# Routed experts as eight loops in line, with the nine tile numbers loaded once per block

## The chip, the cores and the metric

The kernel runs on one core of one Trainium2 chip. The metric is the device time of one execution in microseconds (us), here the median of three runs. TensorE is called PE in the profile (its weight loads PEld), VectorE DVE, ScalarE ACT, GpSimd POOL and SyncE SP; a name with a q behind it (PEldq) is the sequencer of that engine, which handles register loads, branches and waits.

## What is computed

The reference is a four-layer decoder on 1024 tokens of width 256 (two batches of 512). Each layer adds a cross attention over 1024 context rows per batch and then a feed-forward part, both on layer-normed input. The feed-forward parts of layers 0, 2 and 3 are mixtures of eight experts, and only these are touched here:

```python
# layer 0: two experts of eight per token, gated, one shared down projection
for e in range(E):
    h = jnp.einsum('btd,hd->bth', x, W1[e]) + b1[e]
    a, b = jnp.split(h, 2, axis=-1)
    eo = jnp.einsum('bth,dh->btd', a * jax.nn.sigmoid(b), Wo) + bo
    out = out + eo * comb[..., e:e + 1]

# layer 2: one expert per token (argmax), relu
h = jax.nn.relu(jnp.einsum('td,edf->etf', xs, W1) + b1[:, None, :])
y = jnp.einsum('etf,efd->etd', h, W2) + b2[:, None, :]
out = y[rs, jnp.arange(rs.shape[0])]

# layer 3: two experts of eight per token, each _swiglu with inner width 938, beside a shared expert
for e in range(E):
    y = _swiglu(x, experts_gate_up[e], experts_down[e])
    out = out + cw[..., e:e + 1] * y
```

## The kernel before

The kernel computes only the experts that a token has chosen. A routing stage (`route`) works out the choices, sorts the tokens by expert into slots, and gives each expert whole tiles of 128 slots. It leaves nine whole numbers in the tile `tile_start`: expert `e` owns the tiles `tile_start[e]` to `tile_start[e + 1]`. How many tiles an expert has is known only on the device, so each engine must read these numbers into its registers and loop over the tiles.

`routed_experts` is called for layers 0, 2 and 3 (names `L0f`, `L2f`, `L3f`). In this run's data there are 20, 13 and 20 tiles. Each call opens a block in which the five engines run their own programs, with a barrier at either end:

- POOL scatters the token rows to their slots in DRAM with indirect transfers (in `L3f` that has been done earlier), later waits for all stored results and gathers them back per token.
- SP loads the weights of the first experts (`load_sorted`, `load_weights`, line 1740 and below), then the sorted tokens `sorted_x` (line 1766), and then goes through the experts: it stores each finished tile (line 1823) and, behind an expert's last tile, loads the weights of the expert that takes over its buffer. There are `group` weight buffers: two in `L0f` and `L2f`, four in `L3f`.
- PE begins, in `L0f` and `L2f`, with projections of a later layer's keys or values (`kv.project`, line 2069); it has them there to fill the time until the sorted tokens arrive. ACT copies them out to four stages and stores them to DRAM (`kv.take`); in `L0f` DVE takes some of them. Then PE transposes the sorted tokens (line 1862), ACT and DVE copy the transposed tokens out (lines 1903 and 1934), and then the experts follow: per tile the up products (line 1877), the activation on ACT and DVE, the down products (line 1885), and the copy to `sorted_x` on DVE (line 1954). In `L0f` and `L2f` more projections follow the experts.
- In `L3f` there are no projections: the transposes are the first work of PE in the block.

The order of the experts is a loop over groups. On each of PE, ACT, DVE and SP a device loop `Fori(0, E // group)` runs `over_group`, four times in `L0f` and `L2f` and twice in `L3f` (SP's last round is written behind its loop). At the start of a round the engine reads the round's `group + 1` tile numbers, then come the experts of that round, each with its own loop over tiles:

```python
starts = [eng.value_load(tile_start[0:1, bass.ds(e + c, 1)], min_val=0, max_val=NT)
          for c in range(group + 1)]
```

So an engine does 3 loads in each of four rounds (`L0f`, `L2f`), or 5 in each of two (`L3f`). A `value_load` is a TENSOR_LOAD of one number from SBUF, a register operation, a range assertion, and with an address in a register one register operation more. The wait for an expert's weights (`weights_loaded`) compares a semaphore with a number worked out from the round in a register, and bumps a spare semaphore behind it.

Of the kernel before, what the change touches and what calls it, by code (L numbers as in the profile page):

```python
# [38 lines left out]
E = 8  # L39
# [92 lines left out]
def build(nc, a, out):  # L132
    ctx = ExitStack()
    with ctx:
# [52 lines left out]
        spare = sem("spare")  # L187
# [1512 lines left out]
        def routed_experts(name, kind, tiles, hid, choices, own_down=True, bo=False, shared_expert=None,  # L1700
# [18 lines left out]
            with outer:  # L1719
# [75 lines left out]

                def over_group(eng, e, before, body, after=None):

                    starts = [eng.value_load(tile_start[0:1, bass.ds(e + c, 1)], min_val=0, max_val=NT)
                              for c in range(group + 1)]
                    for c in range(group):  # L1800
                        if before:
                            before(c)
                        with eng.Fori(starts[c], starts[c + 1]) as g:
                            body(g, c)
                        if after:
                            after(c)

                def weights_loaded(eng, i):

                    def wait(c):  # L1810
                        eng.wait_ge(w_loaded[c], i * (16 * loads) + 16 * loads)
                        eng.sem_inc(spare, 1)
                    return wait
# [5 lines left out]
                @block.sync  # L1819
                def _(sp):  # L1820
                    def store(g, c):
                        sp.wait_ge(y_taken, g + 2)
                        sp.dma_start(result_by_slot[bass.ds(g * P, P), :],  # L1823
                                     y[:, bass.ds(g, 1), :].rearrange("p a d -> p (a d)")).then_inc(y_stored, 16)

                    if not shared_expert:
                        load_sorted(sp)
                    for c in range(GROUP, group):
                        load_weights(sp, c, c)
                    with sp.Fori(0, E // group - 1) as i:  # L1830
                        over_group(sp, group * i, None, store, lambda c: load_weights(sp, group * i + (c + group), c))
                    over_group(sp, E - group, None, store)
                    if kv:
                        for i in range(STAGES):
                            sp.wait_ge(kv.stored[i], 16 * (kv.cuts[6] // STAGES))
# [14 lines left out]
                @block.tensor  # L1850
                def _(pe):
                    if kv:
                        kv.project(pe, kv.cuts[4], kv.cuts[5])
# [35 lines left out]

                    with pe.Fori(0, E // group) as i:  # L1890
                        over_group(pe, group * i, weights_loaded(pe, i), tile)
                    if kv:
                        kv.project(pe, kv.cuts[5], kv.cuts[6])

                @block.scalar
                def _(act):
                    if kv:
                        if kv.second:
                            kv.high_second(act)
                        kv.take(act, kv.cuts[4], kv.cuts[5])  # L1900
# [20 lines left out]

                    with act.Fori(0, E // group) as i:
                        over_group(act, group * i, weights_loaded(act, i) if biased else None, tile)
                    if kv:
                        kv.take(act, kv.cuts[5], kv.cuts[6])

                @block.vector
                def _(dve):
                    if kv and kv.second:
                        kv.low_second(dve)  # L1930
                        kv.take_second(dve)
# [24 lines left out]

                    with dve.Fori(0, E // group) as i:
                        over_group(dve, group * i, weights_loaded(dve, i) if biased else None, tile)
                    if bo:
# [419 lines left out]
```

## Time and profile before

| | |
|---|---|
| median of 3 runs | 2334.26 us (2333.29 to 2335.37) |
| the profiled execution, its own time | 2335.36 us |
| its span, first to last instruction | 2333.6 us |
| PE busy, share of the span | 2066.2 us, 89% |
| PEld, DVE, ACT, POOL busy | 67%, 53%, 42%, 14% |
| mean granted clock of TensorE | 0.944 |
| DMA, mean over the span | 64 GB/s |
| routed block of layer 0, head / tiles | 595.5 to 644.0 / 644.0 to 763.5 us |
| routed block of layer 2, head / tiles | 1435.0 to 1468.2 / 1468.2 to 1512.0 us |
| routed block of layer 3, head / tiles | 2073.0 to 2085.6 / 2085.6 to 2304.0 us |

The span is the time of the profiled instructions, and the execution's own time is 1.8 us longer. PE is the engine to follow: it is busy nearly everywhere, so the times at which it stands idle are what a change of control flow can add or take. Register loads and branches aren't counted as busy, so they show up as idle time of the engine, put down to "issue" when no semaphore or transfer explains it. The granted clock is a share of full speed; 1.00 is 2.4 GHz and 0.50 is 1.2 GHz.

### The profile page before, as it was taken

To read this page: it belongs to the slowest core of one execution; us is meant where nothing else is said; L and a number is where in the kernel's file an instruction comes from. 1 tells how busy PE (TensorE), PEld (TensorE's weight loads), DVE (VectorE), ACT (ScalarE), POOL (GpSimd) and SP (SyncE) were. 2 spreads that over 40 slices of the span, in tenths; PEclk is the share of its full clock that TensorE was granted. 3 is DMA by queue.
4 is the path that set the end of the run, shared out by engine and by line. 5 is a ranking of instruction groups with operands and counts; after the bars stand their busy time and mean duration, and the time that the engine had idled before them with its cause. 6 is when DMAs were issued, how large, how long until landed. Compare 5 with 4: busy or idle time off the path is not lost. (4 is left out here: it accounts for less than half of the span.)

```text
span 2333.6 us, 41028 instructions
## 1 busy us (share of the span) xinstructions
PE 2066.2 (89%) x14282; PEld 1574.9 (67%) x14283; DVE 1247.5 (53%) x2342; ACT 975.7 (42%) x1778; POOL 322.6 (14%) x360
## 2 busy tenths in 40 slices
PE   5999999999799696689999968759999999889994
PEld 3777777776688465556666646646767776779994
DVE  5555565555322465577777763145666766631111
ACT  3555445544332223356565642235565665211110
POOL 1111111111200200001110001021222221020002
PEclk9999999999999898889999988879999999899997
DMA  2400000002712710100000006331111110242311
GB/s 71 135 11 10 10 10 10 2 10 110 259 57 92 260 61 3 49 9 2 11 2 8 3 31 200 108 128 56 43 52 40 49 49 14 97 172 78 118 63 61
DMA packets 92721, 149.16 MB, mean 64 GB/s; under 512 B 11562, under 2 KB 68786, under 8 KB 88370
## 3 DMA queue, kind: packets, MB, share of 16 engines
q1 hardware_dynamic: 64984, 116.59, 14.9%
q10 hardware_dynamic: 23808, 20.98, 2.6%
q0 software_dynamic: 3840, 10.49, 1.4%
q8 instruction: 45, 0.74, 0.1%
q14 instruction: 44, 0.36, 0.1%
HBM read 103.33 MB, written 44.70 MB: 63 GB/s over the span
## 5 line engine op out<-in xcount | busy, mean ns | idle before, releaser
L763 PE MATMUL psum<-ident,L_prob 128*128 128x128 f32 x3136 | 426.1, 279 | 43.5 <-ACT L_probT L980 35.9
L763 PEld LDWEIGHTS psum<-ident,L_prob 128*128 128x128 f32 x3136 | 353.3, 142 | 156.3 <-ACT L_prob L914 76.3
L1040 DVE TENSOR_REDUCE L_negmax<-psum 128x1 f32<-128x1024 f32 x256 | 301.6, 1220 | 257.5 <-PE psum L718 257.5
L914 ACT ACTIVATE L_prob<-psum,L_negmax 128x1024 f32<-128x1024 f32 x256 | 283.6, 1112 | 285.3 <-DVE L_negmax L1040 285.3
L733 PE MATMUL psum<-L_probT,L_V 128*64 128x256 f32 (+2 forms) x3200 | 349.4, 389 | 5.1 <-ACT L_probT L980 5.1
L718 PE MATMUL psum<-L_K,L_Q 64*128 64x512 f32 (+1 forms) x2048 | 296.6, 418 | 15.1 <-ACT L_prob L914 7.8
L1188 DVE COPY L_probT<-psum 128x512 f32<-128x512 f32 x392 | 252.5, 685 | 74.7 <-PE psum L763 68.4
L733 PEld LDWEIGHTS psum<-L_probT,L_V 128*64 128x64 f32 (+2 forms) x3200 | 188.3, 131 | 137.1 <-issue 67.6
L980 ACT COPY L_probT<-psum 128x512 f32<-128x512 f32 x392 | 210.5, 585 | 138.3 <-PE psum L763 136.5
L718 PEld LDWEIGHTS psum<-L_K,L_Q 64*128 64x128 f32 (+1 forms) x2048 | 182.2, 188 | 78.3 <-issue 35.0
L914 ACT ACTIVATE L_prob<-L_prob,L_negmax 128x1024 f32<-128x1024 f32 x128 | 147.6, 1153 | 157.7 <-DVE L_negmax L1060 157.6
L1056 DVE CUSTOM_DVE_ANT_0 L_prob<-psum,L_mbias 128x1024 f32<-128x1024 f32 x128 | 156.7, 1224 | 42.3 <-PE psum L718 33.7
L1247 POOL TENSOR_TENSOR L_K<-L_k_raw,L_K 128x512 fp32r<-128x512 f32 x80 | 103.7, 1296 | 400.3 <-ACT L_K L906 400.1
L1877 PE MATMUL psum<-L3f_sortedT,L3f_up_sb 128*118 x1280 | 146.7, 277 | 7.6 <-issue 7.6
L1877 PEld LDWEIGHTS psum<-L3f_sortedT,L3f_up_sb 128*118 128x118 f32 x1280 | 146.0, 186 | 9.3 <-issue 8.2
L1229 POOL COPY L_rexp<-L_recip 128x256 f32<-128x256 f32 x84 | 34.3, 409 | 531.1 <-DVE L_recip L1117 522.2
L1912 ACT ACTIVATE L3f_gate<-psum 118x512 f32<-118x512 f32 x40 | 23.9, 597 | 191.4 <-PE psum L1877 191.4
L674 PE MATMUL psum<-L_wqkv,ctxT 128*128 128x128 f32 x768 | 98.6, 283 | 4.5 <-DVE L_V L1101 2.9
L674 PEld LDWEIGHTS psum<-L_wqkv,ctxT 128*128 128x128 f32 x768 | 92.4, 197 | 8.5 <-DVE L_V L1101 3.4
L1944 DVE TENSOR_TENSOR L3f_hidden<-psum,L3f_gate 118x512 f32<-118x512 f32 x40 | 27.7, 692 | 126.7 <-PE psum L1877 126.7
L1877 PE MATMUL psum<-L0f_sortedT,L0f_up_sb 128*128 x640 | 79.0, 284 | 10.8 <-issue 10.8
L1877 PEld LDWEIGHTS psum<-L0f_sortedT,L0f_up_sb 128*128 128x128 f32 x640 | 78.2, 200 | 13.1 <-issue 12.3
(353 smaller groups left out, 2724.3 us busy)
## 6 DMA issues: line engine op xcount, KB each, us to landing
L3f_up_sb<-in_L3f_up SPq DMA_DIRECT2D x8, 1888.0 KB
k_ahead<-ahead_stage ACTq DMA_DIRECT2D x32, 256.0 KB, 3.7
L0f_up_sb<-in_L0f_up SPq DMA_DIRECT2D x8, 1024.0 KB
v_ahead<-values_stage ACTq DMA_DIRECT2D x32, 256.0 KB, 3.4
L_k_raw<-k_ahead SPq DMA_DIRECT2D x16, 512.0 KB, 3.5
L_V<-v_ahead SPq DMA_DIRECT2D x16, 512.0 KB, 3.3
L_mraw<-in_L_mask SPq DMA_DIRECT2D x2, 2048.0 KB, 16.4
ctxT<-in_L3f_down SPq DMA_DIRECT2D x4, 944.0 KB
```

What stands on the lines that cost most here:

```text
L674: last = nc.tensor.matmul(FB[:, i * cols:(i + 1) * cols], ctxT[:, kt, b * SK + t * P:b * SK + (t + 1) * P], wqkv[:, kt, 2 * cols:3 * cols] ...
L718: last = nc.tensor.matmul(S[two][n][:, :], Q[r, b, i, t * P:(t + 1) * P], K[r, b, j, n * N:(n + 1) * N], start=(m == 0), stop=(m == len(pr ...
L733: last = nc.tensor.matmul(o, V[:, b, kt, (h * rows if ncc == 1 else c * P): ((h + 1) * rows if ncc == 1 else (c + 1) * P)], probT[:, hf, h ...
L763: last = nc.tensor.transpose(TR[i][:, j * P:(j + 1) * P], prob[:, s % att.probs, kt * P:(kt + 1) * P], ident[:])
L914: nc.scalar.activation(prob[:, s % att.probs, :], src, ACT.Exp, bias=negmax[:, s:s + 1], accum_out=sums[:, s:s + 1]).then_inc(prob_ready, 1)
L980: nc.scalar.copy(probT[:, hf, h, 4 * i:4 * i + 4, q * P:(q + 1) * P], TR[i][:, :].rearrange("p (k q) -> p k q", q=P)).then_inc(evacuated[i ...
L1040: nc.vector.tensor_reduce(negmax[:, s:s + 1], SPAN[s % 2], AX_X, ALU.max, negate=True).then_inc(max_ready, 1)
L1056: nc.vector.tensor_tensor_reduce(masked[:, s % att.probs, :], src, mb, 1.0, -3e38, ALU.add, ALU.max, top[:, s:s + 1]).then_inc(dve_chain, 1)
L1188: nc.vector.tensor_copy(probT[:, hf, h, 4 * i:4 * i + 4, q * P:(q + 1) * P], TR[i][:, :].rearrange("p (k q) -> p k q", q=P)).then_inc(evac ...
L1229: nc.gpsimd.tensor_copy(rexp[:], recip[:].unsqueeze(3).to_broadcast([P, 2, nh, rows])).then_inc(rsum_ready, 1)
L1247: ins = nc.gpsimd.tensor_tensor(K[:, b, 1, cut], k_raw[:, cut], K[:, b, 0, cut], ALU.subtract)
L1877: last = nc.tensor.matmul(dst[m][:, t, :], up[c][:, hf * half + t, k, m, :], sortedT[:, k, bass.ds(g * P, P)], start=(k == 0), stop=(k == ...
```

## The change

The loop over groups is gone. Each engine reads all nine tile numbers of the block into registers with constant addresses, and the eight experts stand in line, each with its own loop over tiles; the buffer is `e % group`. PE, ACT and DVE do the nine loads at the head of their program in the block; SP does them where its loop began, behind its first weight and token loads. The waits for weights compare with constants, and the spare bump behind them is gone. POOL is as before.

```diff
@@ -1793,23 +1793,24 @@
                 added = shared("ex_added")
                 block = outer.enter_context(nc.Block())
 
-                def over_group(eng, e, before, body, after=None):
-
-                    starts = [eng.value_load(tile_start[0:1, bass.ds(e + c, 1)], min_val=0, max_val=NT)
-                              for c in range(group + 1)]
-                    for c in range(group):
+                def tile_starts(eng):
+
+                    return [eng.value_load(tile_start[0:1, e:e + 1], min_val=0, max_val=NT) for e in range(E + 1)]
+
+                def over_experts(eng, starts, before, body, after=None):
+
+                    for e in range(E):
                         if before:
-                            before(c)
-                        with eng.Fori(starts[c], starts[c + 1]) as g:
-                            body(g, c)
+                            before(e)
+                        with eng.Fori(starts[e], starts[e + 1]) as g:
+                            body(g, e % group)
                         if after:
-                            after(c)
-
-                def weights_loaded(eng, i):
-
-                    def wait(c):
-                        eng.wait_ge(w_loaded[c], i * (16 * loads) + 16 * loads)
-                        eng.sem_inc(spare, 1)
+                            after(e)
+
+                def weights_loaded(eng):
+
+                    def wait(e):
+                        eng.wait_ge(w_loaded[e % group], 16 * loads * (e // group + 1))
                     return wait
 
                 def up_banks(hf):
@@ -1827,9 +1828,11 @@
                         load_sorted(sp)
                     for c in range(GROUP, group):
                         load_weights(sp, c, c)
-                    with sp.Fori(0, E // group - 1) as i:
-                        over_group(sp, group * i, None, store, lambda c: load_weights(sp, group * i + (c + group), c))
-                    over_group(sp, E - group, None, store)
+
+                    def next_weights(e):
+                        if e + group < E:
+                            load_weights(sp, e + group, e % group)
+                    over_experts(sp, tile_starts(sp), None, store, next_weights)
                     if kv:
                         for i in range(STAGES):
                             sp.wait_ge(kv.stored[i], 16 * (kv.cuts[6] // STAGES))
@@ -1849,6 +1852,7 @@
 
                 @block.tensor
                 def _(pe):
+                    starts = tile_starts(pe)
                     if kv:
                         kv.project(pe, kv.cuts[4], kv.cuts[5])
                     for n in range(NT // 4):
@@ -1887,13 +1891,13 @@
                                                         start=(t == 0), stop=(t == tiles - 1))
                         last.then_inc(down_ready, 1)
 
-                    with pe.Fori(0, E // group) as i:
-                        over_group(pe, group * i, weights_loaded(pe, i), tile)
+                    over_experts(pe, starts, weights_loaded(pe), tile)
                     if kv:
                         kv.project(pe, kv.cuts[5], kv.cuts[6])
 
                 @block.scalar
                 def _(act):
+                    starts = tile_starts(act)
                     if kv:
                         if kv.second:
                             kv.high_second(act)
@@ -1919,13 +1923,13 @@
                             if kind != "silu":
                                 last.then_inc(hidden_ready if kind == "relu" else gate_ready, 1)
 
-                    with act.Fori(0, E // group) as i:
-                        over_group(act, group * i, weights_loaded(act, i) if biased else None, tile)
+                    over_experts(act, starts, weights_loaded(act) if biased else None, tile)
                     if kv:
                         kv.take(act, kv.cuts[5], kv.cuts[6])
 
                 @block.vector
                 def _(dve):
+                    starts = tile_starts(dve)
                     if kv and kv.second:
                         kv.low_second(dve)
                         kv.take_second(dve)
@@ -1954,8 +1958,7 @@
                         nc.vector.tensor_copy(y[:, bass.ds(g, 1), :].rearrange("p a d -> p (a d)"),
                                               bank[4][:, 0:D]).then_inc(y_taken, 1)
 
-                    with dve.Fori(0, E // group) as i:
-                        over_group(dve, group * i, weights_loaded(dve, i) if biased else None, tile)
+                    over_experts(dve, starts, weights_loaded(dve) if biased else None, tile)
                     if bo:
                         dve.wait_ge(fixed_loaded, 32)
                         for j in range(TT):
```

What that does to PE's order in the block of `L0f` (`keys_w_high` and `ctx_high` are operands of the projections, `L0f_sorted_x` the sorted tokens, `L0f_up_sb` the expert weights). At the head of the block, before:

```order
L1495 UNCONDITIONAL_BRANCH
L1850 UNCONDITIONAL_BRANCH
L2069 MATMUL psum<-ctx_high,keys_w_high 128x512
L2069 MATMUL psum<-ctx_low,keys_w_high 128x512
L2069 MATMUL psum<-ctx_high,keys_w_low 128x512
```

At the same place now, from the end of the nine pairs of load and register operations:

```order
L1798 TENSOR_LOAD tile_start
L1798 ISA x2
L2072 MATMUL psum<-ctx_high,keys_w_high 128x512
L2072 MATMUL psum<-ctx_low,keys_w_high 128x512
L2072 MATMUL psum<-ctx_high,keys_w_low 128x512
```

All nine loads stand ahead of the first projection, where nothing stood. Between the transposes and the first expert, before (each round of the group loop comes back to the first TENSOR_LOAD of this piece):

```order
L1862 MATMUL psum<-ident,L0f_sorted_x 128x128 x48
L1890 UNCONDITIONAL_BRANCH
L1890 ISA
L1798 TENSOR_LOAD tile_start
L1798 ISA x3
```

and now:

```order
L1866 MATMUL psum<-ident,L0f_sorted_x 128x128 x48
L1805 UNCONDITIONAL_BRANCH
L1805 ISA
L1881 MATMUL psum<-L0f_sortedT,L0f_up_sb 128x128
L1881 ISA
```

The loads between the transposes and the first tile, and those between two rounds, are gone; from one expert to the next only the end of one tile loop and the start of the next remain, as it was before inside a round.

## Rows read from the trace of the kernel before

**Rows 1.** The chain that ended last, third routed block (start us, us, what).
```profile
2085.59 9.06 PE psum L1877 x64
2098.10 6.99 PE psum L1877 x64
2223.43 2.23 issue
2225.66 8.91 PE psum L1877 x64
```

**Rows 2.** Timeline of PE, first routed block (start us, us, engine line op, idle before).
```profile
644.03 6.15 PE L1877 MATMUL psum<-L0f_sortedT,L0f_up_sb 128*128 x32 [4.08 <-issue]
662.66 3.73 PE L1877 MATMUL psum<-L0f_sortedT,L0f_up_sb 128*128 x32
681.30 3.83 PE L1877 MATMUL psum<-L0f_sortedT,L0f_up_sb 128*128 x32 [2.27 <-issue]
740.37 5.46 PE L1877 MATMUL psum<-L0f_sortedT,L0f_up_sb 128*128 x32 [2.25 <-issue]
```

**Rows 3.** Instructions of line 1798: whole run, then 2221.4 to 2225.3, then 678.6 to 681.1.
```profile
L1798 PEldq TENSOR_LOAD <-tile_start x34: 296/306/499, 641.0 to 2224.5; - x34
...
L1798 PEldq FUSED_REGOPS  x9: 46/151/151, 2221.9 to 2224.9; - x9
L1798 PEldq TENSOR_LOAD <-tile_start x5: 300/305/315, 2221.5 to 2224.5; - x5
...
L1798 PEldq TENSOR_LOAD <-tile_start x3: 298/301/308, 678.7 to 680.2; - x3
```

**Rows 4.** Busy times by stretch: us, PE, PEld, DVE, ACT, POOL, then PEclk, DMA share, GB/s.
```profile
644.10:650.00 5.90, 5.90 (x32) 5.90 (x33) 0.61 (x2) 1.28 (x5) 0.00 (x0) 0.59 0.00 0
...
595.50:644.00 48.50, 37.00 (x216) 32.27 (x216) 10.91 (x15) 13.43 (x20) 15.63 (x16) 0.91 0.81 274
```

**Rows 5.** Timeline of PE, second routed block.
```profile
1481.48 1.83 PE L1877 MATMUL psum<-L2f_sortedT,L2f_up_sb 128*128 x8 [3.30 <-DMA L2f_b_sb<-in_L2f_b]
1494.37 1.15 PE L1877 MATMUL psum<-L2f_sortedT,L2f_up_sb 128*128 x8 [2.88 <-issue]
1497.40 1.74 PE L1877 MATMUL psum<-L2f_sortedT,L2f_up_sb 128*128 x8
1503.03 2.07 PE L1877 MATMUL psum<-L2f_sortedT,L2f_up_sb 128*128 x8 [2.73 <-DMA L2f_b_sb<-in_L2f_b]
```

**Rows 6.** Timeline of SP, second routed block: the last of three weight transfers of an expert.
```profile
1478.46 0.33 SPq L1744 DMA_DIRECT2D L2f_b_sb<-in_L2f_b  x1
1489.70 0.33 SPq L1744 DMA_DIRECT2D L2f_b_sb<-in_L2f_b  x1
1493.99 0.33 SPq L1744 DMA_DIRECT2D L2f_b_sb<-in_L2f_b  x1
1500.11 0.33 SPq L1744 DMA_DIRECT2D L2f_b_sb<-in_L2f_b  x1
```

**Rows 7.** Timeline of PE, between the heads of the blocks and the first tiles.
```profile
606.98 0.47 PE L2069 MATMUL psum<-ctx_high,second_w_high 128*128 128x512 f32 x1 [1.51 <-DVE ahead_stage L2119]
627.26 1.97 PE L1862 MATMUL psum<-ident,L0f_sorted_x 128*128 128x128 f32 x16 [1.12 <-DMA L0f_sorted_x<-by_slot]
633.88 6.07 PE L1862 MATMUL psum<-ident,L0f_sorted_x 128*128 128x128 f32 x32 [4.65 <-DMA L0f_sorted_x<-by_slot]
...
1457.58 0.51 PE L2069 MATMUL psum<-values_w_high,again_ctx_high 128*128 128x512 f32 x1 [2.92 <-ACT values_stage L2202]
...
2074.40 5.82 PE L1862 MATMUL psum<-ident,L3f_sorted_x 128*128 128x128 f32 x48 [0.78 <-PEq L1546]
```

**Rows 8.** Timeline of ACT, head of the second routed block.
```profile
1456.85 0.59 ACT L2202 COPY values_stage<-psum 128x512 f32<-128x512 f32 x1 [4.23 <-DMA v_ahead<-values_stage]
```

**Rows 9.** DMA issues: out<-in, engine, count, KB each, median us from issue to landing.
```profile
k_ahead<-ahead_stage ACTq DMA_DIRECT2D x32, 256.0 KB, 3.7
result_by_slot<-L0f_sorted_x SPq DMA_DIRECT2D x20, 128.0 KB, 1.7
```

## Prediction

> **What bounds the kernel now.** PE is busy for 89% of the span, so what counts is where PE stands idle and whether the change fills or widens that. I read the chain that ended last first. In the third routed block it is PE alone, tile after tile of 6.99 us for the up products, with one hole: 2.23 us of "issue" at 2223.43 [rows 1]. Issue means that no semaphore or transfer explains the wait. The place is the seam between the two rounds of the group loop. The tile behind it takes 8.91 us where the others take 6.99.
>
> The timeline of PE in the first routed block shows the same at each of its three seams: 2.27, 2.25 and 2.25 us idle, all "issue" [rows 2] (two of the three rows stand there). The reader should see the contrast with the row at 662.66: that is the first tile of the second expert in a round, and it has no idle time in front of it. Going from one expert to the next costs PE nothing; going from one round to the next costs 2.25 us.
>
> The instructions of the loading line say why. PE's sequencer makes 34 register loads [rows 3]: three in each of eight rounds and five in each of two. At the seam of the third block five loads begin between 2221.5 and 2224.5, so one takes 3.0 / 4 = 0.75 us from start to start; at the first seam of the first block three begin between 678.7 and 680.2, again 0.75. The loads alone take 5 x 0.75 = 3.8 us and 3 x 0.75 = 2.3 us. In the third block PE's sequencer is ahead of the array by some of that time, so only 2.23 show.
>
> **The change, part by part.**
>
> *Seams of blocks one and three.* The loads go, and what is left is the step from expert to expert that costs nothing inside a round. That gives 2.27 + 2.25 + 2.25 = 6.8 us in block one and 2.2 us in block three.
>
> *The clock behind a seam.* The tile behind the third seam of block one takes 5.46 us against 3.73, and the one in block three 8.91 against 6.99 [rows 1, 2]; behind the first seam it is 3.83, as good as full speed. Where a tile is slow the clock is the reason: the first tile of block one, 6.15 us, runs at a granted clock of 0.59 of full speed, that is mostly at the lower level of 1.2 GHz, after an idle time of 4.08 us [rows 2, 4]. Without the seams PE doesn't pause, so I count 1.7 and 1.9 us back. The bounds are nothing (the low clock comes somewhere else) and these 3.6 us.
>
> *Seams of block two.* Here an expert has one to three tiles and two buffers, and the weights may be as late as the loads. The seam idle times are 3.30, 2.88 and 2.73 us [rows 5]. At the first, PE is released by a weight transfer: the last one was issued at 1478.46 [rows 6] and the tile begins 3.02 us later. Taking the loads away changes nothing there. At the second the last transfer was issued at 1489.70; 3.02 us later is 1492.7, and the tile began at 1494.37, so it can come 1.7 us earlier. The next expert gives most of that back: its last transfer goes out at 1493.99, which allows 1497.0 where it began at 1497.40. But the earlier tile frees its buffer earlier, so the transfer at 1500.11 moves to 1498.4, and the tile at 1503.03 to about 1501.4. The block ends 1.6 us earlier. Bounds: 0 and 8.9, the whole idle time.
>
> *Entry into the experts.* Behind the transposes PE did three loads (five in block three) with nothing under them. They go: 2.3 us in blocks one and two, 3.8 us in block three.
>
> *Price of a load in the new form.* Nine per engine and block. The address is constant now, and the register operation of 46 ns between two loads goes: five loads have nine of these operations, 151 ns and 46 ns by turns [rows 3]. With its dispatch I take 0.1 us off 0.75 and get 0.65, so nine cost 5.9 us. The ends are 2.7 us (0.30 each, the load itself) and 6.8 us (0.75).
>
> *Heads of the blocks.* These 5.9 us are the new cost, and the question is what covers them. On ACT and DVE they run beside PE's. SP does them behind its token loads, well before the first result can be stored: nobody waits.
>
> In block three nothing covers them: PE starts its transposes 0.78 us after the barrier [rows 7]. +5.9 us. The idle time that slowed the first tile (9.06 against 6.99 [rows 1]) now lies in front of the transposes; I let its 2.1 us move there and count nothing.
>
> In block one PE has slack between head and experts: it waits 1.51 us for an evacuation, and 1.12 and 4.65 us for the sorted tokens [rows 7], together 7.3. The delay is 5.9 us, and such an idle time lowers the clock of the projections; priced as for the first tile, 6.15 - 3.73 = 2.4 us. 8.3 less 7.3 is +1.0 us. Ends: 0 and 8.3.
>
> In block two the slack is one wait of 2.92 us, for ACT [rows 7]. ACT itself was held by a stage that was not yet stored: 4.23 us, until 1456.85 [rows 8]. 5.9 less 2.9 is +3.0 us. Ends: 0 and 5.9.
>
> The same row says how late stores meet the token loads: the store waited, and the loads went ahead. The Trainium skill (Trainium Kernel Development and Optimization, Key Constraints) says that transfers issued from SP, ACT and POOL run on the same 16 DMA engines and interleave. By that rule the stores of block one, pushed back by the head, would take their share from the token loads: two of 256 KB [rows 9] at the 274 GB/s of that stretch [rows 4] are 1.9 us, and the sum would be 1.9 us higher. I follow the row.
>
> *Sum*, against the profiled execution's 2335.4 us: block one +1.0 - 2.3 - 6.8 - 1.7 = -9.8; block two +3.0 - 2.3 - 1.6 = -0.9; block three +5.9 - 3.8 - 2.2 - 1.9 = -2.0. Together -12.7, which gives **2322.7 us**. The median of the runs is 1.1 us under this execution, too little to matter. The register operation and the spare bump behind each wait for weights go too. I count nothing for them: inside a round they are there today, and the step shows no idle time [rows 2], so the lead of PE's sequencer over the array hides them. Without that lead they would be a small gain.
>
> **The rivals.**
>
> *A. The heads are paid in full.* If the waits in the heads of blocks one and two only move with PE (the evacuations and stores behind them are started by PE's own projections), the head costs 8.3 and 5.9 us, and the clock behind the seams isn't given back. That is 7.3 + 2.9 + 3.6 = 13.8 us more: 2336.5 us, no change. For it: the two waits for evacuation hang on stores that PE's work starts. Against it: the 4.65 us wait for the tokens hangs on POOL and SP, which are not delayed.
>
> *B. Fresh code (the other side).* The loop used the same instructions in every round; now each expert has its own copy. Copies new to the program: six each in blocks one and two, four in block three. If PE had to wait for each to be fetched, for as long as a small transfer takes from issue to landing, 1.7 us [rows 9], that would be 16 x 1.7 = 27.2 us: 2349.9 us, slower. It decides from (2338.9 - 2322.7) / 16 = 1.0 us per copy. Against it: in the first round every expert is new to PE as well, and the step to the second expert shows no idle time (the next experts' tiles follow without a gap in block three too). The Trainium skill (Runtime: NRT & Kernel Launch, Instruction fetch mechanics) says that instructions are fetched ahead in program order, and that a taken branch to a target outside what is held forces a fetch first. By that rule code in line is fetched in time, and the one far branch of each round is what goes; the trace agrees as to the steps inside a round.
>
> *C. The heads cost nothing, and the clock stays up.* No cost in the heads of blocks one and two (4.0 us), the first tile of block one at full speed (2.4), no slow transposes in block three (2.1): 8.5 us better, 2314.2 us. For it: the idle time before the first tile shrinks from 4.08 us to under 2.
>
> *D. The loads are not what makes the seams.* Something else in the change of rounds would keep PE waiting, as the weights do at the first seam of block two. Then 6.8 + 2.2 + 1.6 + 3.6 = 14.2 us are lost: 2336.9 us, no change. Against it: the loads fill the seams to within a few tenths.
>
> **How the numbers follow.** A measurement of this kernel can tell about 0.2% from no change, 4.7 us, so "same" is 2329.6 to 2338.9 us. The forecast has 0.66, with its own range of 2317 to 2328; C 0.14, both faster; A 0.12 and D 0.03, the same; B 0.05, slower. That makes 0.80, 0.15 and 0.05. The range takes in the forecast, most of C (from 2313) and the lower part of A (a head paid in full in block one alone gives 2330.0): 2313 to 2331 us.
>
> **What would show each step.** Right: no idle time over 0.5 us of PE at the seams of blocks one and three; 27 loads on PE, nine at each head, 0.6 to 0.7 us apart; first transposes of block three about 5.9 us later after the barrier, and its first tile about 1.6 us behind the last transpose; the wait for the last two parts of the tokens in block one shrunk from 4.65 us, its end hardly moved; two of three seams in block two shorter by 1.6 us. Wrong: idle time in front of the fourth to eighth expert (B or D), or the transposes of block one later by over 3 us (A). A time over 2330 or under 2313 us would mean that a head was priced wrongly.

## The result, and the profile after

The changed kernel takes 2309.9 us (median of 4 runs, 2305.1 to 2312.4) where the kernel before took 2334.8 beside it: ratio 0.9893, 95% interval 0.9870 to 0.9916. That is 24.9 us, about twice the 12.7 forecast, and outside the range. The profiled execution has 2305.1 us of its own time, a span of 2303.3, and PE is busy for 89% of it as before. It is the fastest of the four, so the two profiled executions lie 30.3 us apart and not 24.9.

The timeline of PE in the changed kernel: block one (its head, the transposes, the first tile, and the tiles at the first and the third place where a seam was, of which [rows 2] show those of before), block two (the first tile and the five that waited), and the head of block three.

```profile
599.44 0.76 PE L2072 MATMUL psum<-ctx_high,keys_w_high 128*128 128x512 f32 x1 [8.67 <-issue]
632.43 1.91 PE L1866 MATMUL psum<-ident,L0f_sorted_x 128*128 128x128 f32 x16
636.21 3.88 PE L1866 MATMUL psum<-ident,L0f_sorted_x 128*128 128x128 f32 x32 [1.87 <-ACT L0f_sortedT L1907]
641.13 3.88 PE L1881 MATMUL psum<-L0f_sortedT,L0f_up_sb 128*128 x32 [1.04 <-ACT L0f_sortedT L1907]
673.70 3.73 PE L1881 MATMUL psum<-L0f_sortedT,L0f_up_sb 128*128 x32
727.74 3.73 PE L1881 MATMUL psum<-L0f_sortedT,L0f_up_sb 128*128 x32
...
1446.02 1.15 PE L1881 MATMUL psum<-L2f_sortedT,L2f_up_sb 128*128 x8 [1.05 <-ACT L2f_sortedT L1907]
1457.81 2.07 PE L1881 MATMUL psum<-L2f_sortedT,L2f_up_sb 128*128 x8 [3.23 <-DMA L2f_b_sb<-in_L2f_b]
1469.55 1.15 PE L1881 MATMUL psum<-L2f_sortedT,L2f_up_sb 128*128 x8 [0.93 <-DMA L2f_b_sb<-in_L2f_b]
1473.78 1.83 PE L1881 MATMUL psum<-L2f_sortedT,L2f_up_sb 128*128 x8 [1.92 <-DMA L2f_b_sb<-in_L2f_b]
1477.52 1.15 PE L1881 MATMUL psum<-L2f_sortedT,L2f_up_sb 128*128 x8 [0.20 <-DMA L2f_b_sb<-in_L2f_b]
1482.53 1.15 PE L1881 MATMUL psum<-L2f_sortedT,L2f_up_sb 128*128 x8 [0.61 <-DMA L2f_b_sb<-in_L2f_b]
...
2052.66 8.12 PE L1866 MATMUL psum<-ident,L3f_sorted_x 128*128 128x128 f32 x48 [6.76 <-issue]
2061.82 7.24 PE L1881 MATMUL psum<-L3f_sortedT,L3f_up_sb 128*118 x64 [1.05 <-ACT L3f_sortedT L1907]
```

The seams of block one are gone: no idle time stands before the tiles at 673.70 and 727.74, and both take 3.73 us. At the head of block one the last 32 transposes wait for ACT and no longer for the tokens, and take 3.88 us where they took 6.07 [rows 7]. Among the tiles of block two PE still waits, but every wait now names a weight transfer, and the five add to 6.89 us where the three of before added to 8.91 [rows 5]. In block three the idle time before the transposes has grown from 0.78 us [rows 7] to 6.76. The transposes behind it take 8.12 us instead of 5.82, and the first tile 7.24 instead of the 9.06 of the chain [rows 1].

The loads of the head of block three (min/median/max in ns, first and last start), and the chain that ended last at the place of the seam of block three:

```profile
L1798 PEldq TENSOR_LOAD <-tile_start x9: 294/303/308, 2046.7 to 2052.0; - x9
```

```profile
2194.39 3.46 PE psum L1889 x16
2197.85 6.99 PE psum L1881 x64
```

Nine loads in 5.3 us from the first start to the last are 0.66 us each. The tile at 2197.85 begins where the down products before it end, at full speed.

To see where the whole gain came from, I cut both spans at the same events: the releases of the barriers, PE's first up product, its last down product. Times are us of the profiled executions:

| stretch | before | after | difference | forecast |
|---|---|---|---|---|
| start to head of block one | 595.2 | 592.6 | -2.7 | 0 |
| block one, head to first tile | 48.8 | 48.6 | -0.2 | -1.3 |
| block one, tiles | 119.9 | 108.4 | -11.5 | -8.5 |
| end of block one to head of block two | 642.0 | 633.0 | -9.0 | 0 |
| block two, head to first tile | 32.9 | 34.8 | +1.9 | +0.7 |
| block two, tiles | 43.6 | 38.8 | -4.8 | -1.6 |
| block three, head to first tile | 11.3 | 15.3 | +4.0 | +2.1 |
| block three, tiles | 215.1 | 209.1 | -6.0 | -4.1 |
| all the rest | 624.9 | 622.8 | -2.0 | 0 |

The blocks give 16.6 us against 12.7. Another 13.7 of the 30.3 lie where the change touches no line; of these 9.0 are in one stretch, which is mainly the attention between the two blocks. The experiments had to explain that stretch.

### The profile page after: what moved, and what is told of

Read it like the earlier page. It is cut to its first block and busy times, and to the rows that moved or that the text cites. A ratio compares the mean times of both kernels' runs of the same rounds, so it can differ in the third digit from the quotient of the medians.

```text
span 2303.3 us, 40592 instructions
## 1 busy us (share of the span) xinstructions
PE 2046.6 (89%) x14282; PEld 1558.9 (68%) x14282; DVE 1246.1 (54%) x2341; ACT 967.2 (42%) x1770; POOL 322.7 (14%) x360
## 5 line engine op out<-in xcount | busy, mean ns | idle before, releaser
L697 PE MATMUL psum<-L_wo,L_OT 128*128 128x256 f32 x312 | 84.4, 394 | 0.0
L1108 DVE TENSOR_TENSOR x<-x,psum 128x512 f32<-128x512 f32 x84 | 57.7, 687 | 37.9 <-PE psum L697 18.9
```

Source lines behind the costliest of these rows:

```text
L697: last = nc.tensor.matmul(FB[:, q * D:(q + 1) * D], OT[:, c, q * P:(q + 1) * P], wo[:, c, :], start=(c == 0), stop=(c == ncc - 1))
```

## The experiments

**The two kernels again** (no edit).

> The kernel before, unchanged, timed against itself. Both theories: ratio 1 within 0.2%. Its profile decides whether the part of the gain that lies outside the routed blocks is the change's: from the end of the first routed block to the head of the second the first profile of before took 642.0 us, that of the changed kernel 633.0. Theory 1 (where the low clock falls outside the blocks differs from execution to execution): this profile differs from 642.0 by 2 us or more. Theory 2 (the shorter block 1 brings a gain behind it): within 1 us of 642.0.

> The changed kernel, unchanged, in five rounds. Ratio 0.989 +/- 0.002. Inside the routed blocks the first profile was 18 us shorter than before; both theories expect 16 to 20 again. From the end of block 1 to the head of block 2: theory 2 expects 633 +/- 1 us, theory 1 anything from 633 to 642.

Measured: the kernel before against itself 1.0001 (0.9984 to 1.0017); the changed kernel 0.9885 (0.9864 to 0.9906), 2304.9 us. The stretch between the blocks was 646.3 us in the first and 631.7 in the second. The first is 4.3 us from the 642.0 of the earlier profile, which is what theory 1 asked for; the second lies just below what either theory allowed. But the difference in code that no one touched comes back with each kernel.

**In line, but with the loads left at the rounds.**

```diff
                     for e in range(E):
+                        if e % group == 0:
+                            starts = [eng.value_load(tile_start[0:1, e + c:e + c + 1], min_val=0, max_val=NT)
+                                      for c in range(group + 1)]
```

> Eight loops in line, but the loads stay at the start of each round (three, or five in block 3), nothing at the heads. If the loads make the seams (theory): PE idle 1.7 to 2.2 us at each seam of blocks 1 and 3, heads as before, time 2329 to 2335 us, ratio 0.997 to 1.000. Rival (the loop over rounds itself, its branches and its waits on register values, costs the time): no idle at the seams, and most of the 25 us gained, ratio under 0.993. Rival B of the prediction (fresh code has to be fetched): slower than before by 5 us or more.

Measured: 0.9953 (0.9936 to 0.9970), lower than expected, and so is the idle time at the seams. The timeline of PE, seams of block one:

```profile
675.86 3.83 PE L1880 MATMUL psum<-L0f_sortedT,L0f_up_sb 128*128 x32 [1.27 <-issue]
704.40 3.83 PE L1880 MATMUL psum<-L0f_sortedT,L0f_up_sb 128*128 x32 [1.26 <-issue]
732.92 3.83 PE L1880 MATMUL psum<-L0f_sortedT,L0f_up_sb 128*128 x32 [1.24 <-issue]
```

Of the 2.25 us of a seam, 1.0 goes with the loop and with addresses in registers, although the three loads still stand there; moving the loads takes away the other 1.26. The tile behind the third seam takes 3.83 us, not 5.46 [rows 2]: with 1.24 us of idle time the clock didn't fall there. Before, it fell behind one of the three seams only: behind the other two, with 2.27 and 2.25 us of idle time, the tile takes 3.83 us as well.

The blocks together are 17.2 us shorter than before, against 16.6 in the changed kernel. So inside the blocks, moving the loads to the heads gained nothing in sum: 5.4 us more in block one, 4.6 and 1.4 less in blocks two and three. What sets the two versions apart is the stretch behind block one, 649.6 us here, 7.6 longer than before, and 633.0 in the changed kernel.

**The heads alone**: the kernel before, with nine loads at the head of PE, ACT and DVE that nothing uses.

```diff
                 @block.tensor
                 def _(pe):
+                    tile_starts(pe)
```

> The kernel before, plus nine loads at the head of PE, ACT and DVE in each routed block that nothing uses; the loop over rounds stays. It prices the heads alone. As the prediction had it: +1.0 in block 1, +3.0 in block 2, +5.9 and a slower stretch of about 2 in block 3, so about +12 us, ratio 1.005. If the heads are paid in full in blocks 1 and 2 too (rival A): +8.3, +5.9 and +8, so +22 us, ratio 1.0095. If they cost nothing in blocks 1 and 2: +8, ratio 1.0034.

Measured: 1.0040 (1.0023 to 1.0056). Cut as above, the head costs 0.35 us in block one, 4.7 in block two and 9.1 in block three (head to last tile), 14.1 together where 12 were forecast. The 0.35 of block one is a balance: the last 32 transposes begin 3.6 us later there, but take 3.88 us and not 6.07, and the first tile takes 5.46 and not 6.15. The timeline of PE in block three:

```profile
2075.43 8.20 PE L1867 MATMUL psum<-ident,L3f_sorted_x 128*128 128x128 f32 x48 [6.67 <-issue]
2089.09 9.80 PE L1882 MATMUL psum<-L3f_sortedT,L3f_up_sb 128*118 x64 [5.46 <-issue]
```

The head adds 5.9 us of idle time and a lower clock makes the transposes 8.20 us instead of 5.82 [rows 7]. Here the five loads of the round are still there, so the first tile is slow as well; in the changed kernel they are gone, and the low clock falls on the transposes far more than on the first tile (8.12 and 7.24 us).

**The heads twice**: the changed kernel with a second set of nine loads, unused.

```diff
+                    tile_starts(pe)
                     starts = tile_starts(pe)
```

> The changed kernel with a second set of nine unused loads ahead of the first on PE, ACT and DVE. The price per load is the difference in the start of block three's transposes: 5.9 to 6.1 us more if a load costs 0.65 to 0.68. Theory (the heads of blocks one and two have slack that the first nine have used up only in block two): block one from head to last tile within 2 us of 156.9 if its slack is the 7.3 us of waits less 5.9 plus what the clock allows; block two 5 to 6 us more than 73.6. Rival (no slack was left after the first set): 5.9 us more in each of the three blocks, 18 us together.

Measured: 0.9977 (0.9960 to 0.9994). Block three starts its transposes 5.7 us later than in the changed kernel, 0.64 us a load, a little under what was expected. From head to last tile block one grows by 5.1 us, block two by 2.5, block three by 5.0. So the first nine loads had used up nearly all the slack of block one, as the rival had it there; in block two, neither number was met.

**Loads at the steps**: in line, no heads; two numbers are read behind the transposes, one more at each step to the next expert.

```diff
+                    return [number(eng, e) for e in range(2)]
...
                     for e in range(E):
+                        if e:
+                            starts.append(number(eng, e + 1))
```

> In line, no heads: the engines read two tile numbers behind the transposes (PE while it waits for the evacuation) and one more at each step from expert to expert. Theory (heads are a plain cost where nothing covers them, and one load per step hides behind the lead of the sequencer): against the changed kernel the head of block three begins its transposes 6 us earlier and its span from head to last tile falls from 224.4 to 216 to 219 us, block two's from 73.6 to 68 to 70, block one's stays within 1 us of 156.9; no idle time over 0.3 us at a step. Together 8 to 13 us less inside the blocks, ratio 0.983 to 0.987 unless the time outside the blocks moves. Rival (a load at a step shows, 0.65 us for each of seven steps): blocks one to three get 4.5 us each back, the kernel is within 0.3% of the changed one.

Measured: 0.9835 (0.9813 to 0.9858), 2294.0 us, the fastest kernel of this study, 0.6% under the changed one. Blocks one to three are 1.9, 5.1 and 8.3 us shorter than in the changed kernel, block one by more than I had expected. The timeline of PE, a step in block one and the first tile of block three:

```profile
660.70 3.83 PE L1887 MATMUL psum<-L0f_sortedT,L0f_up_sb 128*128 x32
...
2055.39 7.24 PE L1887 MATMUL psum<-L3f_sortedT,L3f_up_sb 128*118 x64 [1.05 <-DVE L3f_sortedT L1942]
```

One load at a step shows as 0.1 us (3.83 where other tiles take 3.73); three loads showed as 1.26. The two loads before the first tile of block three lie under the wait for the evacuation. The rival, which had each load show in full, is out.

**A delay behind block one**, by unused loads on DVE, six or fourteen, in the changed kernel, in the one before, and fourteen in the version with loads at the steps.

```diff
                         n_added += TT
+                    if name == "L0f":
+                        dve.wait_ge(added, n_added)
+                        for _ in range(6):
+                            dve.value_load(tile_start[0:1, 0:1], min_val=0, max_val=NT)
```

> The changed kernel with six unused loads on DVE behind its last addition of block one, so that all that follows is some 4 us later. Theory 1 (the time from the end of block one to the head of block two hangs on where the low clock falls, and what comes before it only shifts that): these 632 to 633 us become another number, by 3 us or more, anywhere from 630 to 650. Theory 2 (the change itself makes that stretch shorter, for a reason that a shift doesn't touch): they stay within 1.5 us of 632.3 and the whole kernel is 4 us slower than the changed one.

> The kernel before with the same six unused loads on DVE behind its last addition of block one. Theory 1 (place of the low clock): the 642 to 646 us from the end of block one to the head of block two become another number, from 630 to 650, and the kernel may come out faster than without the shift. Theory 2 (a property of the kernel before): they stay at 642 to 646 us, and the kernel is 4 us slower, ratio 1.0017.

> The changed kernel with fourteen of the unused loads on DVE behind block one, so that what follows is some 9 us later. Theory 1 (the place of the low clock sets the stretch from the end of block one to the head of block two): between 630 and 650 us, and not on a line through 633 without loads and 646 with six; below 643 would show that a longer shift can cost less than a shorter one. Rival (the stretch grows with the shift, about 2 us for each load): above 650 us. The blocks stay as they are in the changed kernel.

> The kernel before with fourteen of the unused loads on DVE behind block one. Theory 1: the stretch behind block one anywhere between 630 and 650 us (642 to 646 without loads, 637.5 with six), the kernel within 0.996 to 1.010. Rival (it falls by about 1 us for each load): below 632 us.

> The version with the loads at the steps, and fourteen unused loads on DVE behind block one. Theory (its gain over the changed kernel is in the blocks and stays there whatever happens outside): blocks one, two and three from head to last tile 155, 68.4 and 216.1 us, within 1.5 us each. The whole time is 9 us more for the shift, and up to 10 more or 5 less by the stretch behind block one: 2298 to 2313 us, still under the kernel before.

Measured: with six, the changed kernel 0.9963 (0.9941 to 0.9985) and the one before 0.9983 (0.9964 to 1.0002). With fourteen, the changed kernel 1.0023 (1.0006 to 1.0040), the one before 1.0004 (0.9988 to 1.0021), the version with loads at the steps 0.9944 (0.9921 to 0.9966), a little above the range given for it.

By the ratios, a delay of some 4 us made the changed kernel 16 to 18 us slower, and one of some 9 us left the kernel before where it was. The stretch behind block one went from 633.0 to 646.1 and 659.1 us in the changed kernel, and from 642.0 to 637.5 and 633.3 in the one before. The blocks stayed within 2.1 us of the same kernel without the delay (1.5 were expected for the version with loads at the steps), and the stretch was not what either of the first two theories said. Theory 2, a fixed property of each kernel, fell. Theory 1, the delay itself, gave 659 where it allowed 650. The rivals set against it, a stretch that grows with each load in the changed kernel and falls with each in the one before, fitted the directions, but for the kernel before not the size (633.3 where under 632 was expected).

Sorting the runs by the stretch showed what the long ones share. In them DVE stops at the attention's loop (`reciprocals`, line 1117, inside `Fori(0, G - 1)` of `phases`) for 2.1 us or more, twice, with "issue" as the reason, and instructions are fetched there. That made theory 3: the length of DVE's program ahead of the loop decides whether its code is fetched again at each turn. The next three runs separate length and delay.

**The same delay on ACT; a longer DVE program without a delay.** First fourteen loads on ACT behind the last addition; then fourteen (changed kernel) and six (kernel before) on DVE at the head of block one.

```diff
                         kv.take(act, kv.cuts[5], kv.cuts[6])
+                    if name == "L0f":
+                        act.wait_ge(added, (1 + choices) * TT if bo else choices * TT)
+                        for _ in range(14):
+                            act.value_load(tile_start[0:1, 0:1], min_val=0, max_val=NT)
...
                 @block.vector
                 def _(dve):
+                    for _ in range(14 if name == "L0f" else 0):
+                        dve.value_load(tile_start[0:1, 0:1], min_val=0, max_val=NT)
```

> The changed kernel with fourteen unused loads on ACT behind the last addition of block one: the same delay as fourteen on DVE, but DVE's program is as in the changed kernel. Theory 3 (what decides the stretch from block one to block two is whether DVE fetches its loop of that stretch again at each turn, and the length of DVE's program ahead of it decides that): the stretch stays at 631 to 636 us, DVE has no pause of over 2 us put down to issue in it, and 14 of the 8 KB fetches of queue 14 fall there, not 24 or 25; the kernel is 9 to 12 us slower than the changed one, ratio 0.992 to 0.995. Theory 1 (the delay moves the low clock): the stretch becomes another number, as with the fourteen on DVE (659 us).

> The changed kernel with fourteen unused loads on DVE at the head of block one, where DVE waits for tens of us anyway: DVE's program is longer by as much as with fourteen behind the block, but nothing is delayed. Theory 3: 24 or 25 fetches of queue 14 in the stretch, two or four pauses of DVE of over 2 us, stretch 642 to 660 us, block one as in the changed kernel within 1.5 us; ratio 0.994 to 1.002. Theory 1 (only a delay counts): stretch 631 to 636 us, as fast as the changed kernel.

> The kernel before with six unused loads on DVE at the head of block one, where DVE has nothing to do. Theory 3: as with six behind the block, the pauses go: 14 or 15 fetches of queue 14 in the stretch in place of 24, stretch 633 to 638 us; the kernel with more instructions is faster than the one before by 4 to 10 us, ratio 0.9955 to 0.9985. Theory 1: stretch 642 to 646 us, ratio 1.000.

Measured: 0.9935 (0.9912 to 0.9957) with the delay on ACT; 0.9980 (0.9962 to 0.9997) with the longer DVE program of the changed kernel; 0.9971 (0.9954 to 0.9989) for the kernel before with six more loads, which by the medians is 8.8 us faster than without them, by the ratio 6.8.

The DMA view of the stretch from the end of block one to the head of block two, by queue (kind: transfers, MB, share). The kernel before:

```profile
q8 instruction: 18, 0.29, 0.2%
q14 instruction: 24, 0.20, 0.1%
```

The changed kernel:

```profile
q14 instruction: 14, 0.11, 0.1%
```

The changed kernel with fourteen loads on DVE at the head of block one:

```profile
q14 instruction: 25, 0.20, 0.1%
```

The kernel before with six loads on DVE there:

```profile
q14 instruction: 14, 0.11, 0.1%
```

Queue 8 moves the same 18 pieces in all of them. No view says whose code a queue fetches; queue 14 is taken for DVE's because its pieces fall where DVE pauses, and because its count follows the loads that were added on DVE and not those on ACT. All profiles, by the transfers of queue 14 in the stretch (8 KB each):

| kernel | queue 14 | stretch, us |
|---|---|---|
| changed; again; delay of 14 on ACT | 14; 14; 14 | 633.0; 631.7; 633.2 |
| loads at the steps | 14 | 635.6 |
| before, DVE longer: by nine a block (PE and ACT too); by 6 or 14 behind block one; by 6 at its head | 15; 15, 14; 14 | 637.8; 637.5, 633.3; 638.7 |
| before; again | 24; 24 | 642.0; 646.3 |
| in line, loads by round | 23 | 649.6 |
| changed, DVE longer: by nine a block (PE and ACT too); by 6 behind block one | 24; 24 | 644.2; 646.1 |
| changed, DVE longer by 14: at the head; behind block one | 25; 25 | 647.0; 659.1 |
| loads at the steps, DVE longer by 14 | 25 | 655.4 |

There is no overlap: with 14 or 15 fetches the stretch is 632 to 639 us, with 23 or more it is 642 to 659. The delay on ACT moves nothing (633.2), the longer program without a delay moves it by 14 us, and six idle loads take the pauses out of the kernel before. Theory 3 holds for the fetches and the pauses; theory 1, by which a delay alone moves the stretch, is out. Two numbers of theory 3's expectations missed: the last run's stretch is 638.7 us where 633 to 638 were expected, and block one of the second run was 4.3 us longer, since PE waited for DVE, which the loads held up at its share of the projections. The timeline of PE there:

```profile
611.53 0.58 PE L2074 MATMUL psum<-second_w_high,ctx_high 128*128 128x256 f32 x1 [4.39 <-DVE second_w_low L2109]
```

How 2.4 us on DVE become more on PE is seen at one turn of the loop. DVE and then PE, in the changed kernel:

```profile
1119.63 0.19 DVE L1117 RECIPROCAL L_recip<-L_sums 128x8 f32<-128x8 f32 x1
1120.23 1.22 DVE L1056 CUSTOM_DVE_ANT_0 L_prob<-psum,L_mbias 128x1024 f32<-128x1024 f32 x1 [0.41 <-PE psum L718]
...
1123.62 1.06 PE L763 MATMUL psum<-ident,L_prob 128*128 128x128 f32 x8 [0.57 <-ACT L_probT L980]
```

and the same instructions with fourteen more loads at the head of block one:

```profile
1127.19 0.20 DVE L1117 RECIPROCAL L_recip<-L_sums 128x8 f32<-128x8 f32 x1 [2.41 <-issue]
1129.59 1.23 DVE L1056 CUSTOM_DVE_ANT_0 L_prob<-psum,L_mbias 128x1024 f32<-128x1024 f32 x1 [2.19 <-issue]
...
1132.98 1.94 PE L763 MATMUL psum<-ident,L_prob 128*128 128x128 f32 x8 [4.88 <-ACT L_probT L980]
```

PE stands for 4.88 us instead of 0.57, and the eight transposes behind that take 1.94 us instead of 1.06, so the clock has fallen too.

Over the whole stretch PE's idle time sorts the runs by DVE's pauses: 98.7 to 102.3 us without one, 104.5 to 106.1 with two, 109.8 to 110.8 in the three runs with fourteen added loads and 25 fetches, where DVE pauses four times (twice a turn, as in the rows above). PE's busy time doesn't sort so cleanly: 530.6 to 539.0 us with 14 or 15 fetches, 535.9 to 548.7 with 23 or more, at granted clocks of 0.91 to 0.92 and of 0.89 to 0.91. Of the 9 us between the first two profiles 3.8 are idle time and 5.3 busy time. The pauses account for the idle time; that they also lower the clock is seen at the turn above, but what sets it over the whole stretch stays open (647.0 and 659.1 us with the same 25 fetches differ in busy time, 537.3 and 548.7).

## Why the prediction was wrong

**The sum** is the step that failed. It has a term for each block and none for the code between them, as if the change couldn't reach that: the stretch from block one to block two, put at nothing, came out 9.0 us shorter (642.0 to 633.0). The change reached it by the length of DVE's program: the kernel before fetches DVE's part of the attention loop again at two turns, the changed one doesn't. The kernel before with six idle loads prices that at 0.9971 of the time (0.9954 to 0.9989), 6.8 us of the 24.9; in its profile the stretch is 3.3 and 7.6 us shorter than in the two of before. The blocks account for the rest: 16.6 us in the profiles, and 0.9893 against 0.9971 is 18 us. They, too, gave more than the 12.7 of the sum, but by themselves they would have left the time inside the range.

Within the blocks, step by step:

- *Seams of blocks one and three*: 6.8 and 2.2 us went, as forecast. But the loads alone aren't the seam, as I had read it: 1.0 of the 2.25 us belong to the group loop and its register addresses.
- *The clock behind a seam*: forecast 1.7 and 1.9. The tiles behind the third seam and in block three went from 5.46 to 3.73 and from 8.91 to 6.99: 1.7 and 1.9.
- *First tile of block one*: I gave the clock's return there to rival C. It came: 6.15 us [rows 2] became 3.88. With the seams and the clock it makes 10.8 of the 11.5 us by which the tiles are shorter.
- *Price of a load*: 0.66 us against 0.65 in block three; in block two PE's head is 6.75 us longer, 0.75 a load.
- *Heads and entry*: block three went nearly as forecast by its parts: +6.0 us of idle time at the head and -4.3 at the entry, the transposes 2.3 us slower and the first tile 1.8 faster. Its sum of -2.0 us is what was measured. In block one the head and the entry together gave 0.2 us, not 1.3, and the parts are not those of the sum. The transposes begin 39.8 us after the barrier where they began at 32.0, the last 32 of them at 43.6 for 38.6: the tokens are there by then, but the head has cost 5.0 us, not 1.0. The entry gave 3.0 (4.08 us of idle time to 1.04), and these 32 transposes 2.2 more at full clock, for which the sum has no term. That the two errors nearly cancel is luck. In block two head and entry cost 1.9, not 0.7: of the 6.75 us PE's waits for ACT took up 0.6 (2.92 us before, 1.40 and 0.88 now) and not 2.92; the entry gave 2.7, and a higher clock 1.6.
- *Seams of block two*: the first stayed (3.30, now 3.23), the second and third shortened (2.88 and 2.73, now 0.93 and 0.20), and part of that came back as a wait of 1.92 us at the expert between them, as forecast. But the tiles gained 4.8 us, not 1.6: the idle time fell by 2.0, and the rest is tiles at a higher clock, which the term left out.

**The rivals.** A was half right. In block one its sign came (the transposes 7.8 us later, where over 3 were to show it) and 5.0 of its 8.3 us were paid, and in block two the waits for ACT moved with PE almost wholly, as it had it. Its time is out: the entries and the clock gave more back than the sum held, and the clock behind the seams came back. C was half right: the clock of the first tile in block one came back; but of its free heads, that of block two cost 4.7 us when added alone, and the slow transposes of block three came, 2.3 us. D is out. B, as I priced it, is out: queue 8 brings three pieces of code during the tiles of block one in the changed kernel, and no tile waits for issue. The DMA view of 641.1 to 749.5:

```profile
q8 instruction: 3, 0.05, 0.2%
```

But its mechanism was the one behind the miss, on another engine, at another place and with the other sign. I looked for fetches among the eight copies on PE; they sat in a loop on DVE that the diff doesn't show. The Trainium skill (Runtime: NRT & Kernel Launch, Instruction fetch mechanics) says that a taken branch to code outside what is held forces a fetch before the engine goes on. By that rule a loop pays at every turn or never, by how its code lies; the trace agrees, with the 2.1 to 3.3 us that DVE stands at line 1117 in the long runs, and with no transfer of queue 14 between 1094 and 1290 us of the changed kernel. That the loop's place against the pieces that are fetched decides it is argued from the counts; the addresses of the code are in no view.

The 2.7 us before block one stay open. That stretch took 592 to 599 us in the profiles, and versions whose code there is the same stand at both ends.

## What to carry to other kernels

A change of control flow has a cost or a gain behind it that its diff doesn't show: compare the instruction fetches and the "issue" pauses of every engine over the whole program before putting a time down to the lines that were edited. Before a verdict of 1%, make the same change of program length without the change; here six idle loads were worth 0.3%, more than a quarter of the result. Numbers that only steer loops are best read one at a time, a step ahead: in this kernel the lead of the sequencer nearly covered that, and nine at the head cost PE 6 us in block three, where nothing covers the head.

## What was not expected of the hardware

- A loop on DVE ran for 200 us without one instruction fetch, or fetched some five pieces of 8 KB at each turn and stood for 2.1 us or more, depending on six to fourteen register loads somewhere ahead of it; six took the pauses out of one kernel, and six put them into the other.
- Three register loads at a step of block one showed 1.26 us on PE and one showed 0.1: at 0.66 us each, the lead of the sequencer over the array covers an estimated 0.6 to 0.7 us there. In block three, by the same estimate, it covers more: the five loads of the version with loads by round showed 1.04.
- The price of idle time on PE is paid twice where the clock falls behind it: 6.76 us of idle made the 48 transposes of block three 2.3 us longer.
